# Gathered rows of an expert block kept as interleaved f16 pairs and turned twice in 32x32 blocks

### What is the reference?

```python
    gate_logits = x_flat @ gate_w.T
    top_k_gates, top_k_idx = jax.lax.top_k(gate_logits, TOP_K)
    top_k_gates = jax.nn.softmax(top_k_gates, axis=1)
    gates = jnp.zeros((T, N_EXPERTS), dtype=x.dtype)
    gates = gates.at[jnp.arange(T)[:, None], top_k_idx].set(top_k_gates)
    h = jnp.einsum('td,ehd->teh', x_flat, experts_w1)
    expert_out = jnp.einsum('teh,edh->ted', jax.nn.silu(h), experts_w2)
    selected = jnp.einsum('ted,te->td', expert_out, gates)
    return (shared + selected).reshape(B, S, D)
```

### What was edited?

High and low halves of an element are now stored side by side in one 4-byte word (low half first). ScalarE and VectorE write every second f16 element of a 128x512 buffer of words. That buffer is the second half of `block_hidden_f32`, which is free at that time. VectorE then transposes the words in 32x32 blocks into the first half of `block_hidden_f32`, and transposes that again into a new buffer `block_x_pairs`, where each word stands in its old place. The hidden products read their moving operand from there, as every second f16 element. The semaphore that releases them is now raised by the second transpose.

```diff
-    xb = [sb("block_x_hi", [P, DT, P], F16), sb("block_x_lo", [P, DT, P], F16)]
+    s_xp = sem("block_x_turned")
     bf = sb("block_hidden_f32", [P, 2, HC], F32)
+    xpair = [bf[:, 1, :], sb("block_x_pairs", [P, DT * P], F32)[:]]
+    xb, xb_used = ([x.bitcast(F16).rearrange("p (t q h) -> p t q h", t=DT, h=2)[:, :, :, 1 - h] for h in range(2)] for x in xpair)
...
-            copy(xb[0][:], pb[4][:].rearrange("p (t q) -> p t q", q=P)).then_inc(s_xh, 1)
+            copy(xb[0], pb[4][:].rearrange("p (t q) -> p t q", q=P)).then_inc(s_xh, 1)
...
-            dve.tensor_copy(xb[1][:], pb[5][:].rearrange("p (t q) -> p t q", q=P)).then_inc(s_xl, 1)
+            dve.tensor_copy(xb[1], pb[5][:].rearrange("p (t q) -> p t q", q=P)).then_inc(s_xp, 1)
+            dve.wait_ge(s_xp, n * 2 + 1)
+            dve.transpose(bf[:, 0, :], xpair[0]).then_inc(s_xp, 1)
+            dve.wait_ge(s_xp, n * 2 + 2)
+            dve.transpose(xpair[1], bf[:, 0, :]).then_inc(s_xl, 1)
...
-                                       [v[:, dt, :] for v in xb], dt == 0, dt == DT - 1)
+                                       [v[:, dt, :] for v in xb_used], dt == 0, dt == DT - 1)
```

### What did one profiled run look like?

The page is one execution under the profiler, slowest core; times in us unless marked ns, Lnnn a source line. Parts: engine busy times, 40 slices in busy tenths (PEclk is TensorE's granted clock), DMA queues, the critical chain, the costliest instruction groups (busy, mean ns, idle before and its releaser), DMA issues. The chain is left out here.

```text
span 1264.0 us, 23492 instructions
## 1 busy us (share of the span) xinstructions
PE 1152.7 (91%) x8588; PEld 714.7 (57%) x8589; DVE 905.1 (72%) x2239; ACT 580.7 (46%) x977; POOL 123.1 (10%) x147
## 2 busy tenths in 40 slices
PE   2699999999999999999999999869998699988998
PEld 1454565555655555655655655445455477766765
DVE  7876887877877877878878874466787673547472
ACT  3651452551551551552552552244456564546462
POOL 4200100100100100100101000000031021011010
PEclk9899999999999999999999999989998899999999
DMA  8022011021020030030030000031377761627430
GB/s 310 9 87 67 1 70 51 1 86 33 0 99 20 0 109 10 0 117 2 0 119 0 0 2 1 9 158 67 136 297 268 269 246 55 235 100 271 166 135 36
DMA packets 30189, 114.99 MB, mean 91 GB/s; under 512 B 2200, under 2 KB 3224, under 8 KB 20896
## 3 DMA queue, kind: packets, MB, share of 16 engines
q1 hardware_dynamic: 29728, 112.83, 24.6%
q0 software_dynamic: 384, 1.05, 0.2%
HBM read 111.78 MB, written 2.10 MB: 90 GB/s over the span
## 5 line engine op out<-in xcount | busy, mean ns | idle before, releaser
L1221 DVE SCALAR_TENSOR_TENSOR weights_split<-w_f,weights_split 128x512 f16<-128x512 f32 x288 | 178.8, 688 | 22.2 <-ACT weights_split L1118 21.5
L289 ACT ACTIVATE probs_t<-p_tp 128x512 f16<-128x512 f32 (+2 forms) x160 | 70.6, 462 | 248.1 <-PE p_tp L768 247.5
L716 PE MATMUL p_sim<-media_cols_hi,q_keyspace 128*128 128x416 f16 (+1 forms) x512 | 174.4, 341 | 4.6 <-DVE q_keyspace L425 3.0
L718 PE MATMUL p_sim<-media_cols_hi,q_keyspace 128*128 128x416 f16 (+1 forms) x512 | 174.0, 340 | 0.0
L717 PE MATMUL p_sim<-media_cols_lo,q_keyspace 128*128 128x416 f16 (+1 forms) x512 | 173.8, 339 | 0.0
L1118 ACT ACTIVATE weights_split<-w_f 128x2048 f16<-128x2048 f32 x72 | 134.8, 1898 | 20.0 <-DMA w_f<-w 11.1
L716 PE MATMUL p_u_media<-media_rows_hi,probs_t 128*128 128x512 f16 (+1 forms) x312 | 120.2, 385 | 5.3 <-DVE probs_t L425 5.3
L717 PE MATMUL p_u_media<-media_rows_lo,probs_t 128*128 128x512 f16 (+1 forms) x312 | 120.0, 385 | 0.0
L718 PE MATMUL p_u_media<-media_rows_hi,probs_t 128*128 128x512 f16 (+1 forms) x312 | 120.0, 385 | 0.0
L1411 PE MATMUL p_bank<-block_x_hi,weights_split 128*128 128x128 f16 x704 | 119.7, 219 | 0.0
L1412 PE MATMUL p_bank<-block_x_lo,weights_split 128*128 128x128 f16 x704 | 119.6, 219 | 0.0
(11 more groups left out here) (290 smaller groups left out, 2560.5 us busy)
## 6 DMA issues: line engine op xcount, KB each, us to landing
w_f<-w SPq DMA_DIRECT2D x72, 1024.0 KB, 5.2
media_f<-ctx SPq DMA_DIRECT2D x8, 3072.0 KB
media_f<-kv_latents SPq DMA_DIRECT2D x16, 128.0 KB
mask_u<-mask SPq DMA_DIRECT2D x8, 200.1 KB, 10.6
media_f<-ctx SPq DMA_DIRECT2D x8, 130.0 KB
residual<-x SPq DMA_DIRECT2D x1, 1024.0 KB, 5.4
probs_t<-wq SPq DMA_DIRECT2D x1, 1024.0 KB, 11.6
probs<-wk_t SPq DMA_DIRECT2D x1, 1024.0 KB, 13.8
```

The source lines that it names most:

```text
L289: return act.activation(out_, in_, ACT.Copy, scale=scale)
L716: pe.matmul(out_, lhs[0], rhs[0], start=first, stop=False)
L718: return pe.matmul(out_, lhs[1], rhs[0], start=False, stop=last)
L1221: last = dve.scalar_tensor_tensor(lo[:, t, :], wst[k][j % 2][:, t, :], WEIGHT_SCALE, hi[:, t, :], ALU.mult, ALU.subtract)
```

### How long did it take before?

| | before |
|---|---|
| median of three runs | 1270.08 us |
| span of the profiled execution | 1264.0 us |
| TensorE matmul busy | 1152.7 us, 91% |
| VectorE busy | 905.1 us, 72% |
| ScalarE busy | 580.7 us, 46% |
| first and last start of the copy of the low halves | 944.7 and 1233.4 us |

### What did the forecast say?

TensorE, nearly without a pause in the 11 gathered blocks, was taken to wait for the gathered rows: 0.15 to 0.3 us a block times 11, called 3 us, everything else nothing. Predicted 1273 us, range 1269 to 1289.

### What happened to the run time?

Run time stayed within half a per cent, up by 0.39%.

The kernel with the change took 1274.36 us (median of 17 runs, 1270.9 to 1279.27), the kernel before, run beside it, 1268.91 us (17 runs, 1264.59 to 1273.95). The ratio is 1.0039, with a 95% interval of 1.0024 to 1.0053: slower by some 5 us (3.0 to 6.7).

What follows compares the result with a forecast made beforehand.

Steps and rivals of the forecast that it cites:

- Two transposes nearly fit into the slack: Between VectorE's cast and a block's first product: 1.38 us of passes against 1.20 to 1.26 us, 0.15 to 0.3 us late.
- a little: Allowance for the handover in each gathered block, within the 0.15 to 0.3 us a block; no size of its own.
- Times 11: All 11 gathered blocks near the end pay 0.15 to 0.3 us each: 1.7 to 3.3 us, called 3.
- I expect that pitch to stay: Hidden products of 128 columns still follow each other 0.05 to 0.06 us apart when reading two bytes of every four.
- the doubling of the distance: Doubled pitch of 192 products in each of 11 blocks, adding over 100 us; chance 4%.
- The later copies and splits add nothing: Slot-gate copy, selection copy and weight splits shift by about as much, mostly into VectorE's existing waits; nothing added.
- The strongest way to a slower end: Transpose costs 1.38 us, twice the nearest row; each block's product 1.5 to 1.7 us late, 17 us in all, 1287 us.

### Why was the prediction right, and where a step of it missed?

The forecast was 1273 us, slower by less than 0.5%; measured were 1274.36 us and 0.39% (0.24 to 0.53%). The direction holds and the time lies in the range, but the sum had one cost missing. That its end came within 1.4 us of the measured time is in part luck: it took 3 us for the whole, where 5.45 us came (interval 3.0 to 6.7), and started from a median of three runs that was 1.2 us above the later one of 17. The main cause of the measured outcome is double: the two transposes make the hidden products of most blocks (8 of 11 in the trace) start 0.4 us late, and the products, which now read every second f16 element, follow each other at 57.8 ns instead of 55.8 ns. With the transposes alone (the high halves stored in one run, the low ones in another, so that the products read at unit step) the kernel took 1271.91 us, with the interleaved layout alone 1272.35 us, each beside 1269.0 us of the kernel before: 2.9 us (interval 1.4 to 4.8) and 3.35 us (1.1 to 5.1). The times don't tell which of the two is the larger.

**Two transposes nearly fit into the slack: right, the late start under-sized.** The forecast set 1.38 us for two passes against a slack of 1.20 to 1.26 us and took 0.15 to 0.3 us a block. Measured was 0.42 us in the fifth block: the first product starts 0.64 us after the last scatter matmul instead of 0.22. The same path in that block measured from the cast's start to the first product is 1.95 us before (1066.14 to 1068.09) and 2.37 us after (1069.05 to 1071.42). The terms: a transpose took 711 ns and not 688 (0.05 us for two); the cast took 0.74 and not 0.69 us, as it writes every second element (0.05); and the handovers, for which the forecast took only "a little", are 0.03 and 0.04 us between the three VectorE passes and 0.14 us from the second transpose to the product. That two further transposes, with no slack left, cost 1.37 us a block (the kernel with four took 1289.46 us) shows that the slack was the reason why the first two were cheap. "Times 11" was too much on the other side: in the trace of the whole change 8 of the 11 blocks start their products late by the transposes. In the other three the scatter ran at a lower granted clock (0.50 to 0.69) and outlasted the second transpose.

**"I expect that pitch to stay": wrong.** The forecast put this term at nothing. The distance between products rose by 2.0 ns, from 55.84 to 57.84 ns, 0.38 us a block and 4.2 us over all 2112 products, and the stretch of products from 119.7 to 123.7 us. It came with the layout alone (57.79 ns) and went with unit step in the same buffer (55.88 ns). Kernels that read with steps of four and eight elements (and so multiply other values) gave 115.7 and 226 ns; the doubling of the distance, which the forecast gave 4%, came only there. Divided by 128 columns, the steps of 4, 8 and 16 bytes take 0.452, 0.90 and 1.77 ns a column, in each case 9 bytes a ns; unit step takes 0.436 ns, and its 2 bytes would need half of that at the same rate. From these four distances it is an inference, not a measurement of the read itself, that the read has a rate of its own and that a step of two elements lies just where it becomes the limit. It fits that the 226 ns stayed the same when the granted clock was 0.50 (226.7 ns) and when it was 1.00 (225.9 ns). The Trainium skill, SBUF — State Buffer, in its note on cachelines, says that bf16 may be strided up to 8 elements for free. The runs with TensorE's moving operand in f16, two bytes as well, differ: two elements cost 2 ns in 56, four doubled the distance, and the measurement decides.

**The later copies and splits add nothing: right.** The selection copy now waits for the slot-gate copy, and starts at 1071.36, 0.06 us before the first product; before, it started 0.26 us after it. VectorE's splits start no later relative to the products either: in the fifth block the low half of the first hidden values starts at 1076.24, 4.82 us after the first product; before it was 5.18 us after (1073.27 and 1068.09). As it comes earlier relative to the products and the products end later, the waits for it (2.8 us, 7 times) shrink to 0.4 us. This is where part of both costs was given back, as single blocks without a fall of the clock show (us; the late start is the change from the first scatter matmul to the first product, the rest that from there to the block's last output product, each against the kernel before, from the starts in the traces):

| block, by its place | whole change: late start, rest | layout alone | transposes alone |
|---|---|---|---|
| 1st, had a wait | +0.43, -0.18 | 0.00, +0.21 | +0.38, -0.37 |
| 5th, had a wait | +0.43, -0.18 | 0.00, +0.21 | +0.38, -0.36 |
| 10th, had a wait | +0.34, -0.09 | 0.00, +0.20 | +0.29, -0.28 |
| 4th, had none | +0.39, +0.39 | 0.00, +0.38 | +0.35, +0.01 |
| 9th, had none | +0.39, +0.38 | 0.00, +0.36 | +0.35, 0.00 |
| sum of a block with a wait | +0.25 | +0.21 | +0.01 |
| sum of a block without | +0.78 | +0.37 | +0.36 |
| 7 with and 4 without | 4.9 | 2.9 | 1.5 |

Where no wait for the low half stood before, both costs are paid in full, 0.78 us a block. Where one did, it held the output products up by some 0.55 us, read from starts (they begin 5.91 us after the first product in the 5th block, 5.36 in the 4th), and both costs were first taken out of that: with the transposes alone nearly nothing was left to pay, with both 0.25 us. The last line is an estimate that counts the blocks with a lower clock like the others. All three sums lie within the intervals of the measured times (3.0 to 6.7, 1.1 to 5.1 and 1.4 to 4.8 us), that for the transposes at its low end; so by the traces the layout is the larger part. Not in it is TensorE's idle time ahead of the next gather, for which the trace names no releaser: 25.2 us before, 25.6 with the whole change, 26.5 with the layout alone and 25.3 with the transposes alone, in one profile of each. Why it differs stays open.

**The strongest way to a slower end, a transpose twice as long as the nearest row: did not come.** It took 711 ns.

### What carries over to other kernels?

An operation put into a gap costs only what sticks out of it, but count the handovers with it: here three of them made half of what stuck out, and the next pair of the same operations, with no gap left, added 1.49 us to the start of the products where the first pair had added 0.42. A wait further on can swallow a cost again: of 0.8 us a block, 0.25 was left where the output products had waited before. A change of layout has a price on the side that reads as well as on the side that writes, and for a product it does not show in the duration of one record; compare the distance between starts, or the busy time of one line whose records overlap. With two costs of equal size, run each part alone before naming a cause: the total fitted either one, and where the times of the parts are too close to tell, compare the same block in the traces.

### What did the runs show of the hardware that had not been expected?

- TensorE's moving operand in f16, 128x128: 55.8 ns from one matmul to the next at unit step, 57.8 ns with every second element, 115.7 ns with every fourth, 226 ns with every eighth.
- With every eighth element the granted clock was 0.64 over 11.8 us of such products alone and 0.50 (1.2 GHz) over the next 6.0 us, while the records showed TensorE busy in all of it; with every fourth the mean clock over the whole run was 0.974. The distance of 226 ns was the same at either level of the clock (225.9 and 226.7 ns), so the products themselves lost nothing by it, but the output products of 512 columns, at unit step, went from 216 to 333 ns from one to the next, in the mean over both levels.
- VectorE turned 128x512 f32 words in 32x32 blocks from SBUF to SBUF in 711 ns, and all 88 records of the three kernels with turns lie between 710 and 714 ns.
- Writing every second f16 of 128x512 out of PSUM took ScalarE 747 instead of 597 ns and VectorE 731 instead of 688 ns.
